# Two-layer graph kernel: resident index table, per-body one-hot columns, 512-wide one-hots, four-row partitions and a partly moved middle stage

## The edit

- **Indices.** All source indices are loaded once (`src_all`). ScalarE copies 16 columns at a time to `idx`, after the group that used the last gathers of that half.
- **One-hots.** `dloc` and `coef` lie in `hot_cols`; VectorE copies a body's 32 columns of each to `hot_now`. Four `tensor_scalar` of 128x128 become two `tensor_tensor` of 128x512 (compare, multiply), around the four additions rather than between them. Bases come from DRAM 16 at a time (`base_now`).
- **Rows.** A partition holds four consecutive nodes of a batch, so a transfer moves 2 KB per partition; TensorE reads `acc` with a stride of four for it. Edge attributes come in transfers of 512 KB, the two halves on different partitions.
- **Middle stage.** `ht @ wa1 + b_apply` is computed and added to a reloaded `x` beside 25 bodies of layer 0 (`pre`). What is left, `acc @ wa2`, reads `acc` itself. The statistics are closed in five chunks, and ScalarE normalises and applies the ReLU in one activation per tile.
- **Steps.** The eleven softmax steps stand 4 bodies apart instead of 8.

```diff
+            def copy_idx(layer, half, h):
+                act.activation(idx[:, h, :], src_all[:, ds(half * 16, 16)], ACT.Copy).then_inc(s_idx[layer], 1)
...
@@ ScalarE, layer0 @@
+                    if k % 4 == 3 and (not isinstance(i, int) or i < NBODY):
+                        copy_idx(0, 2 * i + k // 4 + 2, k // 4)
...
@@ SyncE @@
-            def load_idx(layer, half, h, turn=None):
-                for k in range(4) if turn is not None else ():
-                    sp.wait_ge(s_rows[layer][4 * h + k], 64 * turn)
-                sp.dma_start(idx[:, h, :], src_ring[ds(half, 1), :, :].rearrange("a p t -> (a p) t")).then_inc(s_idx[layer][h], 16)
+            def load_bases(layer, i, h):
+                if later(i):
+                    sp.wait_ge(S[f"sums{layer}_added"], 4 * (8 * i + 4 * h - 6))
+                sp.dma_start(base_now[0:1, h, :], tile_base[ds((2 * i + h) * 16, 16)].rearrange("(a t) -> a t", a=1)).then_inc(S2[f"bases{layer}_loaded"][h], 16)
...
-        STRIDE = 8
+        STRIDE = 4
...
@@ VectorE, sums_and_onehots @@
-                for j in range(G):
-                    if adds:
-                        if later(gs * G + j):
-                            dve.wait_ge(added, gs * G + j)
-                        win = acc[:, ds(at[j], P)]
-                        dve.tensor_tensor(win, win, ps_agg[k % 2][:, j * P:(j + 1) * P], ALU.add).then_inc(added, 1)
-                    if hots:
-                        t = gh * G + j
-                        ins = dve.tensor_scalar(onehot[:, k % 2, j * P:(j + 1) * P], iota[:, :], dloc[:, ds(t, 1)], coef[:, ds(t, 1)],
-                                                ALU.is_equal, ALU.mult)
                 if hots:
-                    ins.then_inc(hot, 1)
+                    hot4 = four(onehot[:, k % 2, :])
+                    dloc4, coef4 = (hot_now[:, n, G * k:G * k + G].unsqueeze(2).to_broadcast([P, G, P]) for n in range(2))
+                    dve.tensor_tensor(hot4, iota[:, :].unsqueeze(1).to_broadcast([P, G, P]), dloc4, ALU.is_equal).then_inc(S["hot_compared"], 1)
+                for j in range(G) if adds else ():
+                    if later(gs * G + j):
+                        dve.wait_ge(added, gs * G + j)
+                    win = acc[:, ds(at[j], P)]
+                    dve.tensor_tensor(win, win, ps_agg[k % 2][:, j * P:(j + 1) * P], ALU.add).then_inc(added, 1)
+                if hots:
+                    dve.wait_ge(S["hot_compared"], layer * NG + gh + 1)
+                    dve.tensor_tensor(hot4, hot4, coef4, ALU.mult).then_inc(hot, 1)
...
@@ TensorE @@
+            def layer0_and_pre(i):
+                c = i - PRE
+                layer0(i)
+                pe.wait_ge(S["ht_loaded"], 16 * c + 16)
+                if later(c):
+                    pe.wait_ge(S["pre_added"], c)
+                products(ps_z[0][:, :], [(tiles(ht_in), w["wa1"])], "b_apply").then_inc(S["pre_in_psum"], 1)
...
+            for c in range(NBATCH):
+                if c == 4:
+                    fill(1)
+                if c >= 2:
                     pe.wait_ge(S["x1_added"], c - 1)
-                products(ps_z[h % 2][:, :], [(tiles(ht_in[h]), w["wa1"]), (tiles(sums_in[h % 2]), w["wa2"])], "b_apply").then_inc(S["x1_in_psum"], 1)
+                products(ps_z[c % 2][:, :], [(quarters(acc[:, c * G * P:(c + 1) * G * P]), w["wa2"])]).then_inc(S["x1_in_psum"], 1)
...
@@ ScalarE, middle stage @@
+            for n, chunk in enumerate(CHUNKS1):
+                act.wait_ge(S["var1_ready"], n + 1)
+                act.activation(columns(sc_a, chunk), columns(var, chunk), ACT.Sqrt, bias=eps[:, :], scale=1.0 / P).then_inc(S["root1_ready"], 1)
+                act.wait_ge(S["scale1_ready"], n + 1)
+                for c in chunk:
...
+                    scaled_rows(lambda t: four(h2_out[h])[:, t, :], lambda t: xq[:, c * G + t, :], c, ACT.Relu).then_inc(S["h2_ready"], 1)
```

More of the change, by code:

```diff
@@ L39 @@
 NPOOL = -(-NG // 8)
[L40 removed]
 NBATCH = -(-(N + P) // (P * G))
 NT = NBATCH * G
+LAST = NT - G
+NLAST = (N - LAST * P) // G
 NP = NT * P
@@ L51, with gnn @@
 BS = ["b_msg", "b2", "b_apply", "b_self", "b_nb", "gamma", "beta"]
-def gnn(nc, x, edge_t, src_ring, dst_halo, dst_tiles, tile_base, weight_flat, mats, we, rows, out):
+def gnn(nc, x, edge_t, src_cols, dst_halo, dst_tiles, tile_base, weight_flat, mats, we, rows, out):
     p_table = nc.dram_tensor("p_table", (NP, P), F32, kind="Internal").ap()
@@ L113, in tiles, with quarters @@
             return [ap[:, t * P:(t + 1) * P] for t in range(G)]
+        def quarters(ap):
+            by_node = ap.rearrange("f (p t) -> f t p", t=G)
+            return [by_node[:, t, :] for t in range(G)]
         def batch(c):
@@ L142, in gnn @@
         wgt = work[:, 10 * 512:10 * 512 + LEN]
-        ef_ring, m1t_sb, m2_sb = work[0:DE, 0:2048], place[6:8], place[8:10]
+        ef_ring, m1t_sb, m2_sb = [work[DE * h:DE * h + DE, 0:2048] for h in range(2)], place[6:8], place[8:10]
         ring4 = [rows_ring[:, 4 * n:4 * n + 4, :] for n in range(6)]
@@ L173, in gnn @@
         S = {n: sem(n) for n in names}
-        pair_names = "ht_stored p_stored h2_loaded self_stored out_stored edges_loaded idx0_loaded idx1_loaded"
+        pair_names = "ht_stored p_stored h2_loaded self_stored out_stored edges_loaded bases0_loaded bases1_loaded"
         S2 = {n: [sem(f"{n}_{h}") for h in range(2)] for n in pair_names.split()}
-        S2 |= {n: [sem(f"{n}_{h}") for h in range(4)] for n in ("ht_loaded", "h2_stored", "self_loaded")}
+        S2 |= {n: [sem(f"{n}_{h}") for h in range(4)] for n in ("h2_stored", "self_loaded")}
         s_x = [sem(f"x_loaded_{n}") for n in range(4)]
         s_rows = [[sem(f"rows{layer}_gathered_{k}") for k in range(8)] for layer in range(2)]
-        s_idx = [S2["idx0_loaded"], S2["idx1_loaded"]]
+        s_idx = [S["idx0_ready"], S["idx1_ready"]]
         block = ctx.enter_context(nc.Block())
@@ L218, in before, with bodies @@
             return c - 1, 1 - h, (i if h else i - 1)
-        def bodies(eng, body, between=()):
+        def bodies(eng, body, between=(), beside=None):
             between = dict(between)
@@ L226, in bodies @@
             at = 1
-            for stop in [*sorted(between), NBODY]:
+            for stop in [*sorted(between), PRE]:
                 if stop > at:
@@ L233, in bodies @@
                     between[stop]()
+            beside = beside or body
+            beside(PRE)
+            with eng.Fori(PRE + 1, PRE + NBATCH - 1) as i:
+                beside(i)
+            beside(PRE + NBATCH - 1)
+            with eng.Fori(PRE + NBATCH, NBODY) as i:
+                body(i)
             for i in range(NBODY, NPOOL + 1):
@@ L262, in rounds, with columns @@
                 self.start, self.n = start + NBATCH, 0
-        STRIDE = 8
+        CHUNKS1 = [range(0, 6), range(6, 12), range(12, 18), range(18, 23), range(23, NBATCH)]
+        def columns(arr, chunk):
+            return arr[:, chunk[0] * G:(chunk[-1] + 1) * G]
+        STRIDE = 4
         at_step = [1 + STRIDE * (n + 1) for n in range(11)]
-        parts = [0, 24, 48, 72, NTF]
+        PRE = at_step[-1] + 6
+        parts = [0, 24, 48, 72, LAST]
         @block.sync
@@ L273, in tiled, with by_batch @@
             def tiled(table, t0, t1):
-                return table[t0 * P:t1 * P, :].rearrange("(t p) f -> p t f", p=P)
+                return table[t0 * P:t1 * P, :].rearrange("(c p t) f -> p c (t f)", p=P, t=G)
+            def by_batch(t0, t1):
+                return xq[:, t0:t1, :].rearrange("p (c t) f -> p c (t f)", t=G)
             def table_rows(table, c):
-                return table[ds(c * (G * P), G * P), :].rearrange("(t p) f -> p t f", p=P)
+                return table[ds(c * (G * P), G * P), :].rearrange("(p t) f -> p t f", t=G)
@@ L288, in _ @@
-            sp.dma_start(dloc[:, :].bitcast(I32), dst_tiles).then_inc(S["tile_arrays_loaded"], 16)
-            sp.dma_start(coef[:, :].bitcast(I32), tile_base.partition_broadcast(P)).then_inc(S["tile_arrays_loaded"], 16)
-            sp.dma_start(base[0:1, :], tile_base.rearrange("(a t) -> a t", a=1)).then_inc(S["tile_arrays_loaded"], 16)
+            for h in range(2):
+                sp.dma_start(we_sb[DE * h:DE * h + DE, :], we).then_inc(S["weights_loaded"], 16)
+            sp.dma_start(src_all[:, :], src_cols).then_inc(S["src_loaded"], 16)
@@ L319, in loads0, with load_pre @@
             def loads0(i):
+                edges0(i, i - PRE if isinstance(i, int) and 0 <= i - PRE < NBATCH else None)
+            def load_pre(c):
+                if later(c):
+                    sp.wait_ge(S["pre_added"], c)
+                sp.dma_start(ht_in, ht_rows[ds(c * P, P), :]).then_inc(S["ht_loaded"], 16)
+                if not isinstance(c, int) or c < NBATCH - 1:
+                    sp.dma_start(xq[:, ds(c * G, G), :], table_rows(x, c)).then_inc(S["x_reloaded"], 16)
+                else:
```

(150 more changed lines are left out.)

87 lines of the change are left out of this document (38 added, 49 removed).

## The program it belongs to

```python
def layer0(h, e, src, dst):
    m = relu(concat([h[src], e]) @ W_msg.T + b_msg)
    m = relu(m @ W_msg2.T + b_msg2)
    mean = segment_sum(m, dst) / max(count(dst), 1)
    return concat([h, mean]) @ W_apply.T + b_apply

def layer1(h, src, dst, weight):
    alpha = segment_softmax(weight, dst)
    agg = unit(segment_sum(alpha * h[src], dst))
    return layernorm(unit(0.5 * (h @ W_self + b_self + agg @ W_nb + b_nb))) * gamma + beta

x = x + layer0(relu(layernorm(x)), edge_attr, src, dst)
x = x + layer1(relu(layernorm(x)), src, dst, edge_weight)
```

## The kernel as it stood

| what | us |
|---|---|
| median of 3 runs | 8545.41 (8543.73 to 8553.88) |
| profiled execution, its own time | 8544.04 |
| span of its trace | 8542.2 |
| first gather of layer 0 starts | 145.4 |
| last gather of layer 0 starts | 4220.2 |
| first gather of layer 1 starts | 4330.8 |
| last gather of layer 1 starts | 8367.0 |
| GpSimd busy | 6179.6 (72%) |
| TensorE matmul busy | 5228.8 (61%) |
| VectorE busy | 3571.4 (42%) |
| ScalarE busy | 1110.0 (13%) |

### Profiler output for the unedited kernel

How to read it: one execution, slowest core, us unless ns; L and a number is a source line. 1 busy time by engine, 2 the same in 40 slices (tenths; PEclk the granted TensorE clock), 3 DMA queues, 4 the chain that set the end, 5 groups by cost and what they waited for, 6 DMA issues and landing times.

```text
span 8542.2 us, 114672 instructions
## 1 busy us (share of the span) xinstructions
PE 5228.8 (61%) x26549; PEld 4028.4 (47%) x26549; DVE 3571.4 (42%) x13889; ACT 1110.0 (13%) x1838; POOL 6179.6 (72%) x6510
## 2 busy tenths in 40 slices
PE   4887888887878888888844444444444444444444
PEld 3555556555555555655634333333333333333333
DVE  6344444334443443443444434333333333333336
ACT  2222222222222222222210000000000000000001
POOL 2777777777777777777657777777777777777773
PEclk9999988999889999898955555555555555555555
DMA  5332323333232332333332222222222222222222
GB/s 158 94 80 77 79 78 78 78 80 79 78 78 79 79 80 78 79 87 104 83 93 67 66 65 64 54 53 53 53 53 53 53 53 53 53 53 53 53 53 71
DMA packets 393173, 613.42 MB, mean 72 GB/s; under 512 B 171379, under 2 KB 248927, under 8 KB 392223
## 3 DMA queue, kind: packets, MB, share of 16 engines
q0 software_dynamic: 206336, 422.99, 19.2%
q1 hardware_dynamic: 186784, 189.85, 8.0%
HBM read 576.45 MB, written 35.92 MB: 72 GB/s over the span
## 4 chain that ended last, share of the span: by engine, by line
POOL 61%; issue 23%; PE 7%; DMA 4%; DVE 3%; POOLq 1%; SPq 1%; DVEq 0%; ACT 0%; ACTq 0%
POOL rows_ring L449 61%; PE bank L907 2%; DMA rows_ring<-p_table,idx 2%; PE bank L969 2%; DMA idx<-in_src_ring 1%; PE bank L966 1%; PE bank L1031 1%; PE bank L904 0%; POOLq L443 0%; DVE acc L629 0%; DVE xq L629 0%; POOLq L445 0%; DVE acc L614 0%; SPq L330 0%; DVE acc L717 0%
## 5 line engine op out<-in xcount | busy, mean ns | idle before, releaser
L449 POOL DMA_INDIRECT rows_ring<-p_table,idx x3224 | 3071.8, 953 | 1147.2 <-issue 1092.0
L780 DVE TENSOR_TENSOR acc<-acc,bank 128x128 f32 x6448 | 1825.9, 283 | 4834.6 <-PE bank L907 4824.1
L449 POOL DMA_INDIRECT rows_ring<-h_table,idx x3224 | 3054.9, 948 | 1027.0 <-issue 982.2
L907 PE MATMUL bank<-onehot,rows_ring 128*128 128x128 f32 x6448 | 1645.8, 436 | 2328.3 <-DMA rows_ring<-h_table,idx 2327.9
L907 PEld LDWEIGHTS bank<-onehot,rows_ring 128*128 128x128 f32 x6448 | 1414.8, 323 | 2559.2 <-issue 2321.7
L783 DVE TENSOR_SCALAR onehot<-iota,dloc,coef 128x128 f32<-128x128 f32 x6448 | 2327.5, 365 | 20.5 <-ACT coef L503 18.5
L907 PEld LDWEIGHTS bank<-wmat,work 128*128 128x128 f32 x7248 | 1090.7, 217 | 48.3 <-DVE acc L848 9.4
L907 PE MATMUL bank<-wmat,work 128*128 128x128 f32 x7248 | 1087.1, 300 | 11.6 <-DVE acc L848 10.0
L969 PE MATMUL bank<-work,we_sb 64*128 64x512 f32 x1612 | 980.0, 690 | 0.0
L966 PE MATMUL bank<-ident,rows_ring 128*128 128x128 f32 x3224 | 544.8, 294 | 658.5 <-DMA rows_ring<-p_table,idx 653.3
L907 PE MATMUL bank<-onehot,work 128*128 128x128 f32 x6448 | 933.8, 292 | 2.4 <-DVE onehot L783 2.3
(11 more groups left out here) (118 smaller groups left out, 838.0 us busy)
## 6 DMA issues: line engine op xcount, KB each, us to landing
work<-in_edge_t SPq DMA_DIRECT2D x403, 256.0 KB
rows_ring<-p_table,idx POOLq DMA_INDIRECT x3224
rows_ring<-h_table,idx POOLq DMA_INDIRECT x3224, 2.5
idx<-in_src_ring SPq DMA_DIRECT2D x404, 8.0 KB, 1.6
ht_rows<-rows_ring SPq DMA_DIRECT2D x25, 256.0 KB, 2.4
p_table<-rows_ring SPq DMA_DIRECT2D x25, 256.0 KB, 2.5
work<-ht_rows SPq DMA_DIRECT2D x25, 256.0 KB, 2.6
h_table<-work SPq DMA_DIRECT2D x25, 256.0 KB, 2.3
```

Of the source, the lines that this page charges most:

```text
L449: pool.indirect_dma_start(out=rows_ring[:, 16 * h + G * k + j, :], out_offset=None, in_=table[:, :], in_offset=bass.IndirectOffsetOnAxis(a ...
L780: dve.tensor_tensor(win, win, ps_agg[k % 2][:, j * P:(j + 1) * P], ALU.add).then_inc(added, 1)
L907: ins = pe.matmul(tiles(dst)[t], left[t], right[t] if isinstance(right, list) else right, start=bias is None and n == 0, stop=n == len(pai ...
```

## A guess before measuring

GpSimd's 6448 gathers, about 8030 us, were taken to bound both layers. From 8545 us, minus 35 (middle stage), 30 (waits for indices) and 15 (gathers slowed by one-hots) gave 8465 us, range 8435 to 8505.

## Measured

Change in run time: +5.0%.

The changed kernel takes 8973.83 us (8967.99 to 8979.4, 8 runs) against 8545.42 us (8540.56 to 8553.88, 8 runs): a ratio of 1.0501 with a 95% interval of 1.0489 to 1.0512. It is 428 us slower; the profiled execution has a span of 8986.0 us.

A forecast was written before the change was run, and what follows sets the result against it.

The forecast's parts named there:

- The new form should not hurt: Wide one-hots beside gathers: harmless, since a 128x512 addition with both operands in SBUF took an undisturbed 0.684 us in layer 1.
- The way to the other side: Both layers: each of 3224 new 128x512 instructions holds up one gather by 0.06 us, 193 us; about 8670 us; slower 0.06.
- VectorE's one-hots are cheaper: Both layers: VectorE's one-hots get cheaper but lie off the path, since GpSimd's gathers bound both layers; no gain counted.
- The middle stage, minus 35 us: Between the layers' gathers: 110.6 us becomes 76 us, with normalising moved to ScalarE, doubled TensorE work and late scalar load gone.
- Waits for indices, minus 30 us: Gathers waited 41.5 us for indices; copies from the resident table need no DMA, but long softmax steps still stall some.
- Short one-hots slow gathers, minus 15 us: Single gathers last 1.00 us or more during one-hots, 40 us over medians; if the four `tensor_scalar` cause that, half goes.
- Start and end within a few us: Kernel's start and end: stay within a few us; strided weight reads may cost what 2 KB rows save.

## Review

### Why the prediction was wrong

I forecast 8465 us from a shorter middle stage, fewer waits for indices and undisturbed gathers. The kernel takes 8974 us, because a gather that starts while VectorE is inside an instruction with two SBUF inputs waits for the end of that instruction. The two new 128x512 instructions that make the one-hots, a compare and a multiply, last 0.69 us, and 1374 of the 6448 gathers are held by one of them: what the gathers last over their medians, the holds, grew from 45 to 506 us, 490 us of it from these two instructions. The new one-hots alone in the old kernel gave 8971.7 us; the old one-hots in the new kernel gave 8525.9 us; the new ones with one input moved to PSUM gave 8485.7 us (on another chip, where the kernel before took 8535.8 us).

The Trainium skill, "SBUF — State Buffer", section "Who interferes with whom", states that a VectorE instruction with two SBUF inputs contends with a GpSimd instruction that reads SBUF. A gather reads its indices in SBUF, and the traces agree in one direction: 1374 of the 1414 gathers that started with over 0.15 us left of such an instruction were held, and none of 1562 once one input lay in PSUM. In the other direction nothing waits: 2011 of the compares and multiplies began inside a gather, and none lasted over 0.73 us. The same page's section "A bandwidth-pool intuition that's wrong (but worth ruling out)" has a DMA issued from GpSimd beside a `tensor_copy` blocked until VectorE's end plus about 115 ns. Here a held gather ends 0.82 us after VectorE's instruction, its own 0.944 us less 0.13 us. How much of it is work done before the stop and how much is time to resume, no run shows.

Point by point:

- **"The new form should not hurt."** This step failed. It rested on the addition of `beta`, the same shape with two SBUF inputs, having 0.684 us beside layer 1's gathers. That looked at the wrong side: it is the gather that waits, and not the VectorE instruction. And its 25 instances all began 0.33 to 0.57 us after one gather's start and ended before the next; with the rest of the change in place but the old one-hots, 24 of the 25 held a gather, 8.3 us in all. The trace before did show the mechanism, in a maximum that I passed over: gathers of 0.944 us at the median had one of 4.332 us and one of 3.98 us. GpSimd in the timeline of the kernel before:

```profile
154.31 0.94 POOL L449 DMA_INDIRECT rows_ring<-p_table,idx  x1 [0.30 <-issue]
155.56 3.98 POOL L449 DMA_INDIRECT rows_ring<-p_table,idx  x1 [0.30 <-issue]
```

and its VectorE:

```profile
135.07 20.30 DVE L717 RECIPROCAL acc<-acc 128x3224 f32<-128x3224 f32 x1
155.28 3.45 DVE L721 TENSOR_TENSOR dloc<-dloc,coef 128x3224 f32<-128x3224 int32 x1
```

  A reciprocal of 20 us (one input) passed beside seven gathers of 0.94 us and a first one of 1.12 us; a subtraction of 3.45 us (two SBUF inputs) held the next until its end at 158.73 us: 3.17 us left at the gather's start, 3.04 us of hold.

- **The way to the other side.** Named rightly, but sized with 0.06 us per instruction, 193 us in all, and given 6 in 100. It had each of the 3224 new instructions hold one gather by 0.06 us; 1374 held one, by 0.36 us on average, 490 us in all. The 0.06 us came from `tensor_scalar` of 0.34 us, which in the kernel before held 347 gathers by what was left of it less 0.13 us, at most 0.10 us. An instruction of 0.69 us leaves more: the mean hold is 0.37 us in layer 1, over 798 gathers.

- **VectorE's one-hots are cheaper.** They are not. In the stretch of layer 1's gathers VectorE was busy for 1557 us before and 1932 us after: the short one-hots had overlapped with the additions between them, and the two wide ones stand around the additions. VectorE stayed off the path all the same, as the run with one input in PSUM shows: VectorE was busy there for 1926 us beside layer 1's gathers, and the kernel was faster than before.

- **Why layer 1 loses more.** There the compare waits for a product that itself follows the landing of a gather, so it comes at the same place in GpSimd's 1.25 us cadence: it holds 759 gathers in 806 groups. In layer 0 compare and multiply hold 576. That TensorE's busier queue spreads the moments there is my reading; no run tests it.

- **The middle stage, minus 35 us.** It gave 26 us. The forecast let VectorE's additions and statistics set the length (its terms add up to 75 us, not the 76 us written). But with `acc` read by a stride as weights, 200 weight loads took 47.0 us, where 416 contiguous ones took 53.0 us, so half the products took nearly the same time, and VectorE's additions waited 11.9 us for them. No run isolates the stride. The weight loads before and after, middle stage:

```profile
L907 PEld LDWEIGHTS bank<-wmat,work 128*128 128x128 f32 x416 | 53.0, 199 | 1.0
```

```profile
L991 PEld LDWEIGHTS bank<-wmat,acc 128*128 128x128 f32 x200 | 47.0, 329 | 3.1 <-DVE acc L842 2.7
```

  And ScalarE's 100 activations did not hide beside VectorE. In the chain of waits of the changed kernel they fill the last 22 us before the stores:

```profile
4445.63 0.78 DVE stat L894 x4
4446.41 0.21 DVE sc_a L884
4446.86 7.74 ACT work L587 x20
...
4456.96 5.39 ACT work L587 x14
4462.36 2.40 ACT work L587 x6
...
4465.42 3.19 ACT work L587 x8
4468.63 2.06 DMA h_table<-work
```

- **Waits for indices, minus 30 us.** They fell from 41.5 to 10.2 us while the held gathers left more time. With one input in PSUM, where no one-hot holds a gather, they are 31.1 us: worth 10 us.

- **Short one-hots slow gathers, minus 15 us.** The holds fell from 45 to 22 us in the run with one input in PSUM, whose one-hots held nothing: worth 23 us. That short one-hots slow gathers was right, but the change as written had wide ones with two SBUF inputs and went the other way.

- **Start and end within a few us.** The start gained 4 us, the end lost 10: in the neighbours' products 200 strided weight loads took 46.7 us instead of 26.1. That this is what lengthened the end is my reading.

Without the holds the sum is near: with one input in PSUM the kernel is 50 us faster than before, where 80 us were forecast, and that kernel has 23 us fewer holds than before. With the old one-hots back it is 19 us faster.

### What to carry to other kernels

Where GpSimd's indirect DMAs set the pace, look for each VectorE instruction beside them whether its inputs all lie in SBUF (the short `tensor_scalar` with its columns held gathers too) and how long it lasts; an engine off the path can still hold the one on it. Look at the maximum of the bottleneck's durations, not only at mean and median, and see what ran on the other engines when the longest one started. If a long two-input instruction is wanted, put one input into PSUM: that alone turned 8974 us into 8486 us, a loss of 5.0% into a gain of 0.6%.

### What the runs showed of the hardware that was not expected

- A gather is exposed at one moment only, its start. Of 2011 compares and multiplies of 128x512 that began while a gather ran, 206 in its first 0.13 us, none held it. Of the gathers that started 0.06 us or more after such an instruction, with over 0.15 us of it left, all 1328 were held, and of 35 that started less than 0.04 us after it, 1. The hold of the 1374 was the rest of the instruction less 0.13 us.
- Moving the compare behind 1.5 us of additions, with the same work in all, changed the time by 121 us (8974 to 8853 us).
- TensorE weight loads that read fp32 columns with a stride of four (16 bytes) were busy for 0.23 us each and contiguous ones for 0.13 us, in the middle stage and in the neighbours' products of the last (granted clock of the stages 0.87 and 0.62 after, 0.82 and 0.61 before). In the products that sum the squares for the norm a contiguous one took 0.21 us already, and a strided one 0.23 us. What makes that difference stays open.
